# A Mamba scan whose C rows for the first batch are made inside the scan, one a step

## The chip, the cores and the metric

One core of a Trainium2 chip runs the whole program. The metric is device time in microseconds (us), the median of several runs. The engines are TensorE (PE in the profile; its weight loads are PEld), VectorE (DVE), ScalarE (ACT), GpSimd (POOL) and SyncE (SP, which issues the transfers). Each runs its own list of instructions in order and waits on semaphores for the others.

## The reference

Two batches of 512 positions with 512 features pass two blocks. Block 0 is an attention and a gated MLP with 4-bit quantised weights; block 1 is a selective state-space layer (Mamba) and a routed low-rank MLP. Only the state-space layer is touched by the change. Cut to what matters:

```python
proj = hidden_states @ W_in.T                   # 512 -> 2 x 1024
u, gate = split(proj, 2)
u = silu(causal_conv4(u) + conv_b)
dt, Bm, Cm = split(u @ Wx.T, [R, R + N])        # R = 32, N = 16
dt, Bm, Cm = rmsnorm(dt), rmsnorm(Bm), rmsnorm(Cm)
delta = softplus(dt @ Wdt.T + dt_bias)
# for every time step, channel d and state n:
state = exp(delta * A) * state + (delta * u) * B_t
y_t = sum_n(state * C_t)
y = (y + u * D_param) * silu(gate)
return y @ W_out.T
```

## The kernel before

Channels lie on the 128 partitions and the 512 positions of a batch along a row. A "group" k (or j) is one batch and one block of 128 channels: 16 groups, the first eight of batch 0. A "step" m of the scan is one group and one of the 16 states n, so m = 16 k + n runs from 0 to 255. All five engines are written as lists of instructions with semaphores, and the order in each list is set by hand: tables of step numbers (GATE_AT, CROW_AT, WO_AT, lines 106 to 108) say at which step a side job is put.

**Before the scan** the kernel goes over the groups j. PE projects the normalised input to u in two halves (`to_u`, L1491, eight float32 passes into bank j % 2); DVE convolves it out of that bank (`convolve`, L745 and three times L748); ACT applies SiLU (`silu_u`, L1190); PE multiplies by Wx (`to_ssm`, L1500), whose sums for batch b gather in bank 4 + b. Once batch 0 is through, ACT squares the sums (`squares`, L1199 and L1200), PE takes means (`mean_square`, L1508), ACT makes the root (`root`, L1205 and L1207, with table loads), DVE scales (`scaled_rows`, L759) and splits the B and C rows into three bf16 parts (`split`, twelve small instructions, L772 to L786). The step size of group 0 comes from `delta_in` (PE, L1531), `softplus` (ACT, L1233 to L1240) and `delta` (DVE, L792).

**C rows.** Each of the 16 C rows is broadcast to 128 partitions by a bf16 matmul (`c_rows`, L1521) and copied by ACT to the tile CR (`c_row`, L1214). For batch 0 PE makes them within the groups 13, 14 and 15, four each, through the banks 2 and 3, and the last four behind group 15; ACT copies the same numbers behind the SiLU of the same group. Then come the last `to_ssm`, the squares of batch 1, and a wait of ACT for all 16 copies. For batch 1 the rows are made one a step, at the steps 115 to 130, through bank 5.

**In the scan**, at step m: PE broadcasts a B row (`b_rows`, L1561, two banks); DVE multiplies it (`times_b`, L800, one step ahead) and runs the scan instruction (L807); ACT has made the decay, `exp(delta * A)`, straight into one of the banks 2 to 4 (L1267), at most three steps ahead; POOL multiplies the state with the C row (L1036), and PE adds these products up with an identity matmul (`sum_states`, L1568, four steps behind). DVE adds the skip term once a group (`gate`, L816) and POOL multiplies with the gate (`times_gate`, L1022) and makes delta * u for the next group (`times_u`, L1015). The side jobs are the gate's projection (`to_gate`, 64 pairs of passes, L1577, through bank 5, at the steps GATE_AT), its SiLU on ACT (`silu_gate`, L1222, a load of the SiLU table ahead of it, and the exponential's table after it, one step behind the last of each four), the root and split of batch 1, the step sizes of the next group (steps 8 to 13 of each), and the output projection of batch 0 (`out_scan`, L1586, at the steps WO_AT).

```python
GATE_AT = [GATE_FROM + q * (GATE_TO - GATE_FROM) // (NK * 4) for q in range(NK * 4)]   # 6 to 112
CROW_AT = {n: BU - NS + 3 + n for n in range(NS)}                                      # 115 to 130
WO_AT = [BU + 12 + 28 * (q // DC) + 3 * (q % DC) for q in range(TS_ * DC)]             # 140 to 245
```

Of the kernel before, what the change touches and what calls it, by code (L numbers as in the profile page):

```python
# [18 lines left out]
ACT = mybir.ActivationFunctionType  # L19
# [3 lines left out]
NB, S, E = 2, 512, 512  # L23
NT = NB * S // P
TS_ = S // P
# [73 lines left out]
DI, NS, RK, KC = 1024, 16, 32, 4  # L99
DC = DI // P  # L100
SP_ = 80
UNITS = DC * NB * NS
BU = DC * NS
NK = DC * NB
GATE_FROM, GATE_TO = 6, 112
GATE_AT = [GATE_FROM + q * (GATE_TO - GATE_FROM) // (NK * 4) for q in range(NK * 4)]
CROW_AT = {n: BU - NS + 3 + n for n in range(NS)}
WO_AT = [BU + 12 + 28 * (q // DC) + 3 * (q % DC) for q in range(TS_ * DC)]

NE, RR = 16, 64  # L110
LC = RR + NE
# [73 lines left out]
def build(nc, x, cst, wqkv, bqkv, w1, w2, w3, w_in, conv, wx, lnw, wdt, acol, w_out, base_w, base_b, lora_a, lora_b, out):  # L185
    ctx = ExitStack()
    with ctx:
# [10 lines left out]
        def bank(b, n=1, rows=P):  # L198
            return psum[0:rows, b * BANK:(b + n) * BANK]
# [68 lines left out]
        CR = at(R0 + 16384, NS * S).rearrange("p (n t) -> p n t", n=NS)  # L268
# [16 lines left out]
        CS = at16(52736, S, SP_)  # L285
# [5 lines left out]
        PICK = at16(small + 144, NS * P, SP_).rearrange("p (n m) -> p n m", n=NS)  # L291
# [154 lines left out]
        def _(dve):  # L446
# [347 lines left out]
            def times_b(m):  # L794
                dve.wait_ge(b_ps, m + 1)
                if m % NS == 0:
                    dve.wait_ge(du_done, m // NS + 1)
                if m >= 3:
                    dve.wait_ge(scan_done, m - 2)
                V.tensor_tensor(DB[:, m % 3, :], DU[:, m // NS % 2, :], bank(m % 2), ALU.mult).then_inc(dbu_done, 1)  # L800
# [41 lines left out]
            for m in range(UNITS):  # L842
                k, n = m // NS, m % NS
                if m + 1 < UNITS:
                    times_b(m + 1)
                scan(m)
                if k >= 1 and n == 3:
                    gate(k - 1)
                if k + 1 < NK and n == 13:
                    delta(k + 1)  # L850
                if m == 6:
                    scaled_rows(1)
                if m >= 8 and m % 2 == 0 and (m - 8) // 2 < 12:
                    split(1, (m - 8) // 2)
                for i in range(TS_):
                    if m == WO_AT[DC * i + DC - 1] + 4:
                        add_scan(i, bank(5))
            gate(NK - 1)
            statistics(3, 0)
# [66 lines left out]
        def _(pool):  # L926
# [97 lines left out]
            times_u(0)  # L1024
            for m in range(UNITS):
                b, n = m // BU, m % NS
                if n == 4 and m > NS:
                    times_gate(m // NS - 1)
                if n == 13 and m + NS < UNITS:
                    times_u(m // NS + 1)  # L1030
                if m < NS or BU <= m < BU + NS:
                    pool.wait_ge(c_ev, NS * b + n + 1)
                pool.wait_ge(scan_done, m + 1)
                if m >= GN:
                    pool.wait_ge(ysum, m - GN + 1)
                G_.tensor_tensor(G[:, m % GN, :], HS[:, m % 4, :], CR[:, n, :], ALU.mult).then_inc(g_done, 1)  # L1036
# [4 lines left out]
        def _(act):  # L1041
# [150 lines left out]
            def squares(b):  # L1192

                act.wait_ge(ssm_ps, b + 1)
                if b:
                    act.wait_ge(pn_done, b)
                    act.wait_ge(cs_done, b)
                    act.wait_ge(bs_done, b)
                A.activation(SQ, bank(4 + b)[0:SP_], ACT.Square).then_inc(sq_done, 1)  # L1199
                A.activation(SS, bank(4 + b)[0:SP_], ACT.Copy).then_inc(ss_ev, 1)  # L1200
# [8 lines left out]
            def c_row(b, n):  # L1209

                act.wait_ge(c_ps, NS * b + n + 1)
                if b:
                    act.wait_ge(g_done, BU - NS + n + 1)
                A.activation(CR[:, n, :], bank(5 if b else 2 + n % 2), ACT.Copy).then_inc(c_ev, 1)  # L1214

            def silu_gate(q):

# [24 lines left out]
            for j in range(NK):  # L1242
                silu_u(j)
                if j == DC:
                    squares(0)
                if j == DC + 2:
                    root(0)
                if j == NK - 3:
                    A.preload_act_table_set("natural_log_exp_and_others")
                    for part in range(3):  # L1250
                        softplus(0, part)
                if j >= NK - 3:
                    for n in range(4 * (j - NK + 3), 4 * (j - NK + 3) + 4):
                        c_row(0, n)
            A.preload_act_table_set("natural_log_exp_and_others")
            for n in range(12, NS):
                c_row(0, n)
            squares(1)
            act.wait_ge(c_ev, NS)
            SP_AT = (10, 11, 12)  # L1260
            for m in range(UNITS):
                k, n = m // NS, m % NS
                if n == 0:
                    act.wait_ge(d_done, k + 1)
                if m >= 3:
                    act.wait_ge(scan_done, m - 2)
                A.activation(bank(2 + m % 3), D[:, k % 2, :], ACT.Exp, scale=AC[:, NS * (k % DC) + n:NS * (k % DC) + n + 1])\  # L1267
                 .then_inc(da_done, 1)
                if m == 3:
                    A.preload_act_table_set("natural_log")  # L1270
                    root(1)
                    A.preload_act_table_set("natural_log_exp_and_others")
                if n in SP_AT and k + 1 < NK:
                    softplus(k + 1, SP_AT.index(n))
                for q in range(NK):
                    if m == GATE_AT[4 * q + 3] + 1:
                        silu_gate(q)
                        A.preload_act_table_set("natural_log_exp_and_others")
                for r in range(NS):
                    if m == CROW_AT[r] + 1:  # L1280
                        c_row(1, r)

            evac_ln(3)
            for i in range(NT):
# [12 lines left out]
        def _(pe):  # L1297
# [198 lines left out]
            def to_ssm(j):  # L1496

                b, c = divmod(j, DC)
                pe.wait_ge(u_done, j + 1)
                mm = T.matmul(bank(4 + b)[0:SP_], WX[:, c, :], U[:, b, c, :], start=(c == 0), stop=(c == DC - 1))  # L1500
                if c == DC - 1:
                    mm.then_inc(ssm_ps, 1)
# [6 lines left out]

            def c_rows(b, n):  # L1510

                pe.wait_ge(cs_done, b + 1)
                if n == 0:
                    pe.wait_ge(pick_done, 1)
                    if b:
                        pe.wait_ge(gs_done, NK)
                if b and n:
                    pe.wait_ge(c_ev, NS + n)
                elif n >= 2:
                    pe.wait_ge(c_ev, n - 1)  # L1520
                T.matmul(bank(5 if b else 2 + n % 2), PICK[:, n, :], CS, start=True, stop=True).then_inc(c_ps, 1)  # L1521

            def delta_in(k):
                b, c = divmod(k, DC)
# [7 lines left out]

            for j in range(NK):
                to_u(j, 0)
                if j >= NK - 3:
                    c_rows(0, 4 * (j - NK + 3))
                    c_rows(0, 4 * (j - NK + 3) + 1)
                to_u(j, 1)
                if j >= NK - 3:
                    c_rows(0, 4 * (j - NK + 3) + 2)  # L1540
                    c_rows(0, 4 * (j - NK + 3) + 3)
                if j:
                    to_ssm(j - 1)
                if j == DC + 1:
                    mean_square(0)
                if j == DC + 4:
                    delta_in(0)
            for n in range(12, NS):
                c_rows(0, n)
            to_ssm(NK - 1)  # L1550
            pe.wait_ge(conv_done, NK)
            pe.wait_ge(ld_wi, 16)

# [36 lines left out]
            for m in range(UNITS + 4):  # L1590
                if m < UNITS:
                    b_rows(m)
                if m >= 4:
                    sum_states(m - 4)
                if m < UNITS and m % NS == 8 and m // NS + 1 < NK:
                    delta_in(m // NS + 1)
                if m == 3:
                    mean_square(1)
                for q in range(NK * EC):
                    if m == GATE_AT[q]:  # L1600
                        to_gate(q // EC, q % EC)
                for n in range(NS):
                    if m == CROW_AT[n]:
                        c_rows(1, n)
                for q in range(TS_ * DC):
                    if m == WO_AT[q]:
                        if q == 0:
                            pe.wait_ge(ld_wo, 16)
                            pe.wait_ge(c_ev, NB * NS)
                        elif q % DC == 0:  # L1610
                            pe.wait_ge(x_scan, q // DC)
                        out_scan(q // DC, q % DC, bank(5))
# [84 lines left out]
```

## Time and profile before

| | us |
|---|---|
| median of 3 runs | 1441.65 (1438.78 to 1442.74) |
| the profiled execution's own time | 1443.57 |
| its span, first to last instruction | 1441.8 |
| PE busy | 1220.7 (85%) |
| DVE busy | 1172.5 (81%) |
| ACT busy | 813.1 (56%) |
| POOL busy | 555.4 (39%) |

The span goes over stages with different limits, so shares of the whole say little about one stage. The projection of the state-space layer begins at 705.7 us, the first instruction of the scan runs at 812.11, and its last one ends near 1287.

### The profile page before, as it was taken

The page shows a single profiled execution, that of the slowest core. Times are in us where ns is not written, and L with a number is a line of the kernel's source. Part 1 is how long each engine was busy: PE and PEld are TensorE (multiplying, and loading weights), DVE is VectorE, ACT ScalarE, POOL GpSimd, SP SyncE. Part 2 cuts the span into 40 slices and gives each one's busy share as a digit, 9 for nine tenths or more (in the row PEclk, how much of TensorE's full clock was granted, in tenths as well). Part 3 has the DMA queues.
Part 4 walks back from the last instruction along what each step waited for, and adds up shares of the span by engine and source line. Part 5 has one row for each costly group of instructions (what it writes and reads, how often), then busy time and mean ns, then how long its engine had stood idle before and what let it go on. Part 6 is the DMA issues. An engine that isn't in the chain of part 4 may idle for free.

```text
span 1441.8 us, 13461 instructions
## 1 busy us (share of the span) xinstructions
PE 1220.7 (85%) x3960; PEld 511.6 (35%) x3960; DVE 1172.5 (81%) x1586; ACT 813.1 (56%) x1007; POOL 555.4 (39%) x566
## 2 busy tenths in 40 slices
PE   6778888886678888978796889999889888878998
PEld 3433333331333333433342233333323332324643
DVE  7878888885999999996665599999999999973211
ACT  1148888887888888972114566676754444421110
POOL 0267577543000000000000277777777777860000
PEclk9959999999879999999897799999998999998799
DMA  6000000000000000200000000000100000020000
GB/s 255 1 1 2 2 2 2 1 2 1 15 30 15 30 12 0 74 0 27 33 1 0 0 1 0 0 1 1 58 1 1 0 1 0 1 81 19 8 22 29
DMA packets 17270, 26.22 MB, mean 18 GB/s; under 512 B 7504, under 2 KB 7760, under 8 KB 16944
## 3 DMA queue, kind: packets, MB, share of 16 engines
q1 hardware_dynamic: 17200, 25.37, 5.1%
q8 instruction: 33, 0.54, 0.2%
q14 instruction: 37, 0.30, 0.1%
HBM read 23.13 MB, written 2.10 MB: 17 GB/s over the span
## 4 chain that ended last, share of the span: by engine, by line
PE 34%; DVE 23%; issue 21%; POOL 13%; ACT 7%; DMA 1%; SPq 1%; POOLq 0%; DVEq 0%; ACTq 0%
POOL arena L1036 12%; DVE arena L641 5%; PE psum L1655 4%; PE psum L1568 4%; DVE arena L572 3%; DVE arena L807 3%; PE psum L1491 3%; PE psum L1348 3%; PE psum L1447 2%; PE psum L1377 2%; PE psum L1462 2%; PE psum L1318 2%; ACT arena L1114 2%; PE psum L1366 2%; PE psum L1304 1%
## 5 line engine op out<-in xcount | busy, mean ns | idle before, releaser
L1036 POOL TENSOR_TENSOR arena<-arena 128x512 f32<-128x512 f32 x256 | 327.0, 1282 | 115.5 <-DVE arena L807 105.5
L807 DVE TENSOR_TENSOR_SCAN arena<-psum,arena 128x512 f32<-128x512 f32 x256 | 311.5, 1217 | 1.1 <-issue 1.0
L1568 PE MATMUL psum<-arena 128*128 128x512 f32 x512 | 278.8, 626 | 34.4 <-POOL arena L1036 32.6
L1267 ACT ACTIVATE psum<-arena 128x512 f32<-128x512 f32 x256 | 175.3, 690 | 197.3 <-DVE arena L807 177.9
L1114 ACT ACTIVATE arena<-arena 128x1024 f32<-128x1024 f32 (+2 forms) x210 | 223.9, 1107 | 51.4 <-DVE arena L641 37.9
L641 DVE SCALAR_TENSOR_TENSOR arena<-arena 128x1024 f32<-128x1024 f32 (+2 forms) x182 | 207.1, 1190 | 0.0
L572 DVE TENSOR_REDUCE arena<-psum 128x1 f32<-128x512 f32 x256 | 169.8, 685 | 41.4 <-PE psum L1348 39.1
L800 DVE TENSOR_TENSOR arena<-arena,psum 128x512 f32<-128x512 f32 x256 | 170.7, 667 | 12.8 <-PE psum L1561 12.1
L1462 PE MATMUL psum<-arena 128*128 128x512 f32 (+1 forms) x352 | 163.8, 626 | 17.4 <-ACT arena L1149 17.4
L932 POOL TENSOR_TENSOR arena<-arena 128x4 f32<-128x4 f32 x8 | 8.9, 1114 | 396.1 <-DVE arena L465 396.1
L1065 ACT ACTIVATE arena<-psum 128x1024 f32<-128x1024 f32 x128 | 126.1, 1021 | 40.4 <-PE psum L1366 40.2
L949 POOL TENSOR_TENSOR arena<-arena 128x1024 f32<-128x1024 f32 x42 | 98.8, 2352 | 108.4 <-ACT arena L1102 108.4
L1568 PEld LDWEIGHTS psum<-arena 128*128 128x128 f32 x512 | 91.6, 195 | 131.0 <-POOL arena L1036 90.9
L1348 PE MATMUL psum<-arena 96*128 96x512 bf16 x256 | 104.2, 414 | 14.2 <-DVE arena L572 13.6
L1561 PE MATMUL psum<-arena 80*128 80x512 bf16 x256 | 100.8, 394 | 10.1 <-DVE arena L800 9.8
L1462 PEld LDWEIGHTS psum<-arena 128*128 128x128 f32 (+1 forms) x352 | 69.1, 199 | 109.0 <-issue 86.9
L1447 PE MATMUL psum<-arena 128*128 128x512 f32 (+1 forms) x176 | 86.1, 642 | 11.9 <-issue 8.9
L1366 PE MATMUL psum<-arena 98*128 98x512 bf16 x256 | 77.5, 386 | 17.2 <-ACT arena L1065 15.4
L1047 ACT ACTIVATE arena<-psum 128x512 f32<-128x512 f32 x32 | 19.1, 597 | 102.1 <-PE psum L1304 102.1
L1577 PE MATMUL psum<-arena 128*128 128x512 f32 x128 | 67.6, 610 | 5.3 <-ACT arena L1222 5.0
L1377 PE MATMUL psum<-arena 128*32 128x512 f32 x512 | 69.2, 612 | 0.1
L1586 PE MATMUL psum<-arena 128*128 128x512 f32 x128 | 63.2, 613 | 2.6 <-POOL arena L1022 2.2
(160 smaller groups left out, 1533.1 us busy)
## 6 DMA issues: line engine op xcount, KB each, us to landing
arena<-w SPq DMA_DIRECT2D x20, 256.0 KB, 3.0
arena<-w_in SPq DMA_DIRECT2D x2, 2048.0 KB, 8.1
arena<-w SPq DMA_DIRECT2D x1, 2752.0 KB, 18.0
arena<-x SPq DMA_DIRECT2D x2, 1024.0 KB, 8.9
arena<-arena SPq DMA_DIRECT2D x128, 1.0 KB, 1.7
arena<-w_out SPq DMA_DIRECT2D x1, 2048.0 KB, 9.0
arena<-lora_b SPq DMA_DIRECT2D x1, 2048.0 KB, 8.4
out<-arena SPq DMA_DIRECT2D x8, 256.0 KB, 2.0
```

Of the source, the lines that this page charges most:

```text
L572: V.tensor_reduce(MX[:, g % 2, t, j:j + 1], bank(n % 2), AXX, ALU.max, negate=True).then_inc(max_read, 1)
L641: V.scalar_tensor_tensor(acc, mark, step, acc, ALU.mult, ALU.add).then_inc(done, 2)
L800: V.tensor_tensor(DB[:, m % 3, :], DU[:, m // NS % 2, :], bank(m % 2), ALU.mult).then_inc(dbu_done, 1)
L807: V.tensor_tensor_scan(HS[:, m % 4, :], bank(2 + m % 3), DB[:, m % 3, :], 0.0, ALU.mult, ALU.add)\
L1036: G_.tensor_tensor(G[:, m % GN, :], HS[:, m % 4, :], CR[:, n, :], ALU.mult).then_inc(g_done, 1)
L1065: A.activation(PR[:, step % 3, 2 * q:2 * q + 2, :], bank(2 + 2 * q, 2).rearrange("p (j t) -> p j t", j=2), ACT.Exp, scale=HD ** -0.5)\
L1114: A.activation(like(MARK[:, t % NMARK], unit), src, ACT.Sign, scale=float(SIGNS[i][0]), bias=const("edge_bias", src.shape[0])[:, i:i + 1]) ...
L1267: A.activation(bank(2 + m % 3), D[:, k % 2, :], ACT.Exp, scale=AC[:, NS * (k % DC) + n:NS * (k % DC) + n + 1])\
L1348: T.matmul(bank(n % 2), QT[0:KROWS, g % 4, j, t * P:t * P + P], QT[0:KROWS, g % 4, REP, :], start=True, stop=True).then_inc(max_ps, 1)
L1447: mm = T.matmul(bank(6 + k % 2), HT[0:n, h, i * P:i * P + P], DQ3[0:n, h, :], start=(h == lo), stop=(h == hi - 1))
L1462: mm = T.matmul(bank(2 + 2 * w + b)[0:n], DQT[:, h % 2, w, c, 0:n], XNT[:, c, b * S:b * S + S], start=(c == 0), stop=(c == EC - 1))
L1568: T.matmul(bank(6 + k % 2), ident, G[:, m % GN, :], start=(n == 0), stop=(n == NS - 1)).then_inc(ysum, 1)
```

## The change

The rows 4 to 15 of batch 0 are made at the scan's steps 4 to 15 instead of ahead of it, through bank 5; the rows 0 to 3 stay ahead, two each behind the groups 14 and 15. The last `to_ssm` goes to step 1 on PE, the squares of batch 1 to step 2 on ACT, its means to step 16 on PE, its root to step 18, its `scaled_rows` to step 24 and its splits to the steps 26 to 37, one a step (they were in the scan already, at the steps 3, 6 and every second one from 8 to 30). The gate products begin at step 20 instead of 6 and still end at 110. POOL's product with the gate moves from the fifth to the thirteenth step of a group, the output projection of batch 0 by three to six steps. DVE gets one explicit wait for the last two SiLUs.

```diff
-GATE_FROM, GATE_TO = 6, 112
+GATE_FROM, GATE_TO = 20, 112
-CROW_AT = {n: BU - NS + 3 + n for n in range(NS)}
-WO_AT = [BU + 12 + 28 * (q // DC) + 3 * (q % DC) for q in range(TS_ * DC)]
+CROW_AT = {(0, n): n for n in range(4, NS)}
+CROW_AT.update({(1, n): BU - NS + 3 + n for n in range(NS)})
+WO_AT = [BU + 18 + 27 * (q // DC) + 3 * (q % DC) for q in range(TS_ * DC)]
...
                 if m % NS == 0:
                     dve.wait_ge(du_done, m // NS + 1)
+                if m < 2:
+                    dve.wait_ge(u_done, NK - 1 + m)
...
-                if m == 6:
+                if m == 24:
                     scaled_rows(1)
-                if m >= 8 and m % 2 == 0 and (m - 8) // 2 < 12:
-                    split(1, (m - 8) // 2)
+                if 26 <= m < 38:
+                    split(1, m - 26)
                 for i in range(TS_):
-                    if m == WO_AT[DC * i + DC - 1] + 4:
+                    if m == WO_AT[DC * i + DC - 1] + 3:
                         add_scan(i, bank(5))
...
-                if n == 4 and m > NS:
+                if n == 12 and m > NS:
                     times_gate(m // NS - 1)
...
-                A.activation(CR[:, n, :], bank(5 if b else 2 + n % 2), ACT.Copy).then_inc(c_ev, 1)
+                A.activation(CR[:, n, :], bank(2 + n % 2 if NS * b + n < 4 else 5), ACT.Copy).then_inc(c_ev, 1)
...
-                if j >= NK - 3:
-                    for n in range(4 * (j - NK + 3), 4 * (j - NK + 3) + 4):
-                        c_row(0, n)
+                if j >= NK - 2:
+                    for n in range(2):
+                        c_row(0, 2 * (j - NK + 2) + n)
             A.preload_act_table_set("natural_log_exp_and_others")
-            for n in range(12, NS):
-                c_row(0, n)
-            squares(1)
-            act.wait_ge(c_ev, NS)
+            act.wait_ge(c_ev, 4)
...
-                if m == 3:
+                if m == 2:
+                    squares(1)
+                if m == 18:
                     A.preload_act_table_set("natural_log")
                     root(1)
...
-                for r in range(NS):
-                    if m == CROW_AT[r] + 1:
-                        c_row(1, r)
+                for b, r in itertools.product(range(NB), range(NS)):
+                    if m == CROW_AT.get((b, r), -9) + 1:
+                        c_row(b, r)
...
             def c_rows(b, n):
-                pe.wait_ge(cs_done, b + 1)
+                at_ = NS * b + n
                 if n == 0:
+                    pe.wait_ge(cs_done, b + 1)
                     pe.wait_ge(pick_done, 1)
-                    if b:
-                        pe.wait_ge(gs_done, NK)
-                if b and n:
-                    pe.wait_ge(c_ev, NS + n)
-                elif n >= 2:
-                    pe.wait_ge(c_ev, n - 1)
-                T.matmul(bank(5 if b else 2 + n % 2), PICK[:, n, :], CS, start=True, stop=True).then_inc(c_ps, 1)
+                if at_ == 2 or at_ == 3 or at_ >= 5:
+                    pe.wait_ge(c_ev, at_ - 1 if at_ < 4 else at_)
+                if at_ == 4:
+                    pe.wait_ge(sq_done, NB)
+                    pe.wait_ge(ss_ev, NB)
+                if at_ == NS:
+                    pe.wait_ge(gs_done, NK)
+                T.matmul(bank(2 + n % 2 if at_ < 4 else 5), PICK[:, n, :], CS, start=True, stop=True).then_inc(c_ps, 1)
...
             for j in range(NK):
                 to_u(j, 0)
-                if j >= NK - 3:
-                    c_rows(0, 4 * (j - NK + 3))
-                    c_rows(0, 4 * (j - NK + 3) + 1)
                 to_u(j, 1)
-                if j >= NK - 3:
-                    c_rows(0, 4 * (j - NK + 3) + 2)
-                    c_rows(0, 4 * (j - NK + 3) + 3)
                 if j:
                     to_ssm(j - 1)
...
-            for n in range(12, NS):
-                c_rows(0, n)
-            to_ssm(NK - 1)
+                if j >= NK - 2:
+                    for n in range(2):
+                        c_rows(0, 2 * (j - NK + 2) + n)
...
-                if m == 3:
+                if m == 1:
+                    to_ssm(NK - 1)
+                if m == NS:
+                    pe.wait_ge(c_ev, NS)
                     mean_square(1)
...
-                for n in range(NS):
-                    if m == CROW_AT[n]:
-                        c_rows(1, n)
+                for b, n in itertools.product(range(NB), range(NS)):
+                    if m == CROW_AT.get((b, n)):
+                        c_rows(b, n)
```

## Rows read from the trace of the kernel before

**Rows 1.** Windows by stage: stretch, its length, busy time and count by engine, granted clock, DMA share, GB/s.

```profile
764.90:812.10 47.20, 29.05 (x52) 9.73 (x51) 16.62 (x25) 19.01 (x31) 1.26 (x1) 0.72 0.00 0
...
850.00:900.00 50.00, 45.82 (x110) 16.78 (x108) 49.56 (x61) 31.77 (x43) 37.34 (x28) 1.00 0.00 0
...
1027.00:1056.00 29.00, 24.80 (x70) 9.38 (x69) 29.00 (x35) 21.45 (x37) 22.91 (x19) 0.99 0.00 1
```

**Rows 2.** Timeline of PE, 758 to 832: start, length, engine, line, operation, idle time before and its releaser.

```profile
764.91 3.60 PE L1491 MATMUL psum<-arena 128*128 128x512 f32 x4
768.34 0.60 PE L1521 MATMUL psum<-arena 80*128 80x512 bf16 x2
...
779.11 1.07 PE L1521 MATMUL psum<-arena 80*128 80x512 bf16 x2 [8.45 <-ACT arena L1214]
...
785.61 1.88 PE L1491 MATMUL psum<-arena 128*128 128x512 f32 x4
...
803.56 1.07 PE L1521 MATMUL psum<-arena 80*128 80x512 bf16 x2 [4.49 <-ACT arena L1214]
```

**Rows 3.** Timeline of DVE, 758 to 832.

```profile
770.81 0.81 DVE L745 TENSOR_SCALAR arena<-psum,arena 128x512 f32<-128x512 f32 x1
...
787.53 0.81 DVE L745 TENSOR_SCALAR arena<-psum,arena 128x512 f32<-128x512 f32 x1 [13.56 <-PE psum L1491]
...
790.62 0.68 DVE L792 TENSOR_TENSOR arena<-arena 128x512 f32<-128x512 f32 x1
799.11 0.81 DVE L745 TENSOR_SCALAR arena<-psum,arena 128x512 f32<-128x512 f32 x1 [7.81 <-PE psum L1491]
...
812.11 1.22 DVE L807 TENSOR_TENSOR_SCAN arena<-psum,arena 128x512 f32<-128x512 f32 x1
```

**Rows 4.** Timeline of ACT, 758 to 832.

```profile
774.00 0.63 ACT L1190 ACTIVATE arena<-arena 128x512 f32<-128x512 f32 x1 [5.53 <-DVE arena L748]
774.65 1.28 ACT L1249 ACT_TABLE_LOAD   x1
775.95 0.69 ACT L1233 ACTIVATE arena<-psum,arena 128x512 f32<-128x512 f32 x1
...
778.39 1.06 ACT L1214 ACTIVATE arena<-psum 128x512 f32<-128x512 f32 x2
...
811.33 2.73 ACT L1267 ACTIVATE psum<-arena 128x512 f32<-128x512 f32 x4
```

**Rows 5.** Timeline of PE in the gate stretch, 878 to 912.

```profile
896.89 0.38 PE L1561 MATMUL psum<-arena 80*128 80x512 bf16 x1
897.11 1.02 PE L1568 MATMUL psum<-arena 128*128 128x512 f32 x2
897.97 1.02 PE L1577 MATMUL psum<-arena 128*128 128x512 f32 x2
...
901.21 1.12 PE L1577 MATMUL psum<-arena 128*128 128x512 f32 x2 [1.13 <-ACT arena L1222]
```

**Rows 6.** Timeline of DVE in the gate stretch, 878 to 912.

```profile
899.01 1.22 DVE L807 TENSOR_TENSOR_SCAN arena<-psum,arena 128x512 f32<-128x512 f32 x1
...
900.72 1.22 DVE L807 TENSOR_TENSOR_SCAN arena<-psum,arena 128x512 f32<-128x512 f32 x1
902.59 0.69 DVE L800 TENSOR_TENSOR arena<-arena,psum 128x512 f32<-128x512 f32 x1 [0.64 <-PE psum L1561]
```

**Rows 7.** Timeline of DVE, 810 to 860.

```profile
820.09 1.22 DVE L807 TENSOR_TENSOR_SCAN arena<-psum,arena 128x512 f32<-128x512 f32 x1 [1.04 <-issue]
```

**Rows 8.** Timeline of DVE, 827 to 870: two of the twelve splits.

```profile
841.76 0.95 DVE L781 COPY arena<-arena 16x512 bf16<-16x512 bf16 x1
...
846.31 0.28 DVE L783 COPY arena<-arena 16x512 bf16<-16x512 bf16 x1
```

**Rows 9.** Timeline of DVE in the stretch of the output products, 1060 to 1110.

```profile
1086.21 0.69 DVE L800 TENSOR_TENSOR arena<-arena,psum 128x512 f32<-128x512 f32 x1 [0.82 <-PE psum L1561]
```

**Rows 10.** Windows of 5 us: the granted clock in the column after POOL.

```profile
842.00:847.00 5.00, 4.38 (x7) 1.74 (x8) 4.91 (x7) 2.83 (x4) 3.75 (x4) 0.66 0.01 2
```

## The prediction, made before the changed kernel had run

> **What bounds the kernel now.** I read the stages first, by the busy time of each engine in stretches [rows 1]. In the gate stretch VectorE (DVE) works 49.56 of 50 us, and in the stretch where the second batch's C rows are made 29.00 of 29: the scan is bound by DVE, one multiplication by B and one scan a step, 1.71 us from one scan's start to the next (899.01 and 900.72) [rows 6]. So a microsecond inside the scan is only lost or won if it lengthens or shortens DVE's own chain. The 47.20 us ahead of it (764.90 to 812.10) are another matter: TensorE (PE) 29.05, DVE 16.62, ScalarE (ACT) 19.01 us busy, POOL next to nothing. Nothing is saturated there; engines wait in turn.
>
> PE's order shows who waits [rows 2]. After the first half of the projection of j = 13 it makes two C rows (768.34) and then stands 8.45 us until ACT has copied row 0 out of its bank. ACT copies only after the SiLU of j = 13, a table load and the softplus of the first step: the first two copies begin at 778.39 [rows 4]. The same happens for j = 14 and 15, 4.50 and 4.49 us. PE holds the next projection behind these waits, so DVE is idle 13.56 us before the convolution of j = 14 and 7.81 before that of 15 [rows 3]. Then come four more C rows, the last Wx product, the squares of the second batch, and the first scan at 812.11.
>
> **The new order before the scan, step by step.** Up to 768.34 nothing differs. At the higher clock a float32 matmul is two passes of 0.43 us (L1568: 897.11 to 897.97, 0.86 a pair [rows 5]); the lower clock gives 0.86 a pass (764.91 to 768.34 for four [rows 2]). The C rows at 768.34 already ran at the higher level, 0.60 us for two overlapping ones.
> - PE: second half of projection 13, four passes, 1.72: 770.06. Wx product of j = 12, 0.86: 770.92. Projection 14, eight passes, 3.43: 774.35. DVE began convolution 14 0.20 us after the last pass (785.61 plus 1.72, against 787.53 [rows 2, 3]), so now at 774.55: **13.0 us** earlier.
> - PE: the Wx product of 13 waits for the SiLU begun at 774.00, 0.63 long [rows 4], and ends at 775.5; two C rows, 0.43: 775.9; projection 15: 779.35; convolution 15 at 779.55. DVE's sum for the first step, 0.68 us [rows 3], starts when the softplus ends at 778.39 and is over by 779.2, in time. That is 19.6 us earlier than 799.11, **6.6 more**.
> - ACT: from the start of a convolution to its SiLU 3.19 us (770.81 to 774.00 [rows 3, 4]): SiLU of 15 from 782.74 to 783.4; two C copies, 1.06: 784.4; a table load, 1.28: 785.7; first exponential to first scan 0.78 (811.33 to 812.11): 786.5. Against 812.11 that is **25.6 us**, 6.0 of them here.
>
> Off this path: the SiLU of 14 has its table at 779.7 (778.39 plus 1.28) and its copies done by 781.4; POOL's product for the first step needs DVE's sum (779.2) and is done near 780.5; times_b's new wait for the last SiLU (783.4) ends before the first exponential. All wait behind ACT's 785.7. The last Wx product, now behind the second B row, and the squares, now behind the third exponential, must only be ready for step 18. SP's next load still waits for the last gate product, which stays at step 110.
>
> What could spoil it is PE's clock. Were both projections at the lower level, each would take 3.43 us more: at the bad end 25.6 less 6.9, 18.7. I keep 25.6, as PE runs from 764.91 to 779.35 with no wait over 0.3 us, and in the trace it fell back only behind waits of over a microsecond. Above 25.6 I allow 0.5.
>
> On the table load a page speaks against this path. Behind the load of 1.28 us at 774.65 the next function ran at 775.95, as the softplus that ended by 778.39 shows [rows 4]: load and four functions fit between 774.63 and 778.39. The Trainium skill, ScalarE: Activation LUTs, section "What ACT_TABLE_LOAD costs", states a drain of about 1380 ns beside the load of 1283 ns for every switch. By it the path would be 1.4 us longer, and the gain of this stage 24.2. The trace agrees on the load and shows no room for the drain; the row decides.
>
> **The twelve C rows inside the scan.** One row a step is one pass of 0.22 us on PE (L1561 of the same form, 896.89 to 897.11 [rows 5]) and one copy of 0.53 on ACT (1.06 for two). The nearest row is the same pattern in the second batch: 16 rows, one a step, in the stretch from 1027.00, with the softplus among them, and DVE without a gap [rows 1]. I take nothing. The cover is ACT, 21.45 of 29 us busy, and PE, 24.80 of 29. If it is gone, one copy a step stands ahead of the next exponential: 12 x 0.53 = 6.4, the upper bound; a gain is excluded, since DVE's own work stays the same.
>
> The root of the second batch, moved from step 3 to 18, holds ACT for three loads and two functions; DVE waited 1.04 us for it at 820.09 [rows 7]. The exponentials run equally far ahead at step 18, so the wait moves: nothing, between -1.0 and +1.0.
>
> **The gate products, packed closer.** 64 pairs of passes in 92 steps instead of 106. PE's step is 0.22 + 0.86, and a pair adds 0.86: 1.60 us before, 1.68 after, against DVE's 1.71. That still fits, but one bank holds the gate, and PE must wait for ACT's SiLU (with its load) before the next group of four. Where that group begins one step later, PE waited 1.13 us and DVE 0.64 behind it (901.21, 902.59 [rows 5, 6]). By the list of steps this happens 4 times before; DVE stood still twice, 1.3 in all, since at the other two it had a split or a sum to do. After, it happens 8 times (behind 24, 30, 47, 53, 70, 76, 93, 99). By the same test six have 0.6 us of such work on DVE, two (70, 76) don't: 1.3. At 55, 78 and 101 a further pair follows at once, 1.94 us of PE against 1.71: 0.7 in all. That is 2.0, so **0.7 more** than before; bounds: -1.3 (no wait at all) and 8 x 0.64 + 0.7 - 1.3 = +4.5.
>
> **The splits**, one a step (26 to 37) instead of every second. A 16 x 512 copy took 0.95 us at 841.76, with POOL behind its extra product, and 0.28 at 846.31 [rows 8]; two of the twelve were held this way, 0.67 each. Now POOL's two extra products (steps 28 and 29) lie inside the stretch, and I take one more: **0.7**; bounds -1.3 and 12 x 0.67 - 1.3 = +6.7.
>
> POOL's product with the gate moves next to its product for the next step; that one waits for DVE's sum anyway, and the states' products before it have 0.4 us a step to spare: nothing; bounds -1 and +2. The output products shift by three to six steps: DVE stands three times among them (0.82 at 1086.21 [rows 9] is a typical one), which the same number of products at nearly the same spacing leaves as it is; nothing, bounds -2 and +2. The tail is unchanged.
>
> **Sum.** 25.6 - 0.7 - 0.7 = 24.2 us. The profiled execution took 1443.57 (a span of 1441.8 and 1.8 around it, which the change doesn't touch): 1419.4. It lies 1.9 above the median of the runs, 1441.65, so the median becomes **1417.5**.
>
> **The rivals.**
> 1. *PE becomes the bound in the gate stretch.* After a handover PE has only 0.03 us a step to catch up. For: 1.68 of 1.71. Against: DVE's sums of every sixteenth step and the splits, and PE's own handover waits shrink when it is late. If PE's waits at handovers (eight of 1.1) all reached DVE: 8.8, plus 0.7, less 1.3: 8.2 instead of 0.7, so 1425. Chance 0.12.
> 2. *DVE and POOL shut each other out in the splits.* For: the copy of 0.95. Against: ten of twelve ran free. With all twelve held, +6.7 instead of 0.7: 1423.5. The Trainium skill, SBUF — State Buffer, states that the two share a port pair as an exclusive lock held for a whole instruction; the trace's 0.95 agrees in kind. Chance 0.07.
> 3. *The gain is given back by the C rows*: PE, waiting for a copy, withholds B rows from DVE. For: the waits of 8.45 [rows 2]. Against: the second batch's stretch. 1417.5 + 6.4 = 1424. Chance 0.04.
> 4. *Slower: the lower clock holds through the start of the gate stretch.* With no gate products until step 20, PE idles more, and in one stretch of 5 us the granted clock was 0.66 [rows 10], which is 1.2 GHz for part of it. At 1.2 GHz a step with gates is 3.36 us, 1.65 more than DVE's: from 15 such steps on, the change loses. Over 26 steps, 43 us: 1460. Against: that fall was over within the stretch, and the clock was 1.00 from 850 to 900 [rows 1]. Chance 0.03.
> 5. *The early start changes nothing*, as something else releases the scan at 812 (about 1441). Against: each of its inputs is traced above. Chance 0.02.
>
> **How the numbers follow.** My forecast has 0.72, with its own range 1412 to 1424. Rivals 1 to 3 reach to 1428, and what lies beyond (4, 5 and overlaps of 1 and 2) has under 0.2: range 1412 to 1428. A measurement here can tell about 0.3%, 4.3 us. Faster 0.95, same 0.02, slower 0.03.
>
> **What would show it.** The convolution of j = 14 near 774.5 and the first scan near 786.5, counted from a projection that begins at 705.7; PE without a wait over a microsecond in between. C rows in the first sixteen steps with DVE idle by 1 us at most until step 16; a wait of about a microsecond at step 19. Then two to five waits of 0.3 to 0.7 us in the gate stretch. Wrong: a first scan after 793, more than 8 us of idle DVE within the scan, or a granted clock under 0.9 across steps 20 to 60.

## The result, and the profile after

The changed kernel takes 1425.86 us (median of 5 runs, 1423.9 to 1430.75) against 1441.65: a ratio of 0.9894, 95% interval 0.9871 to 0.9917. The direction was forecast, and the time lies in the stated range of 1412 to 1428. It lies outside the forecast's own part of it, 1412 to 1424, in the part that was held open for the rivals 1 to 3. The size, 24.2 us forecast and 15.8 measured, was missed. The page of the profiled execution (1425.86 us), span and busy time by engine:

```profile
span 1424.0 us, 13435 instructions
...
PE 1209.7 (85%) x3960; PEld 508.1 (36%) x3960; DVE 1177.5 (83%) x1586; ACT 812.7 (57%) x1007; POOL 556.6 (39%) x566
```

Its own time is 17.7 us below that of the execution shown before (which lay 1.9 above its median; this one lies on it). Four distances add up to it: the first convolution of the stage begins 1.0 us earlier (nothing that the change touches); from there to the first scan 77.2 us instead of 102.7, so 25.5 gained; from the first to the last scan start 482.1 us instead of 473.3, so **8.8 lost**; behind the scan nothing.

**Ahead of the scan** the timeline of DVE (start, length, engine, line, operation, idle time and releaser) answers to [rows 3]:

```profile
769.85 0.81 DVE L746 TENSOR_SCALAR arena<-psum,arena 128x512 f32<-128x512 f32 x1
...
773.60 0.81 DVE L746 TENSOR_SCALAR arena<-psum,arena 128x512 f32<-128x512 f32 x1 [0.58 <-PE psum L1493]
...
778.72 0.81 DVE L746 TENSOR_SCALAR arena<-psum,arena 128x512 f32<-128x512 f32 x1 [0.40 <-PE psum L1493]
...
785.62 1.22 DVE L810 TENSOR_TENSOR_SCAN arena<-psum,arena 128x512 f32<-128x512 f32 x1 [1.97 <-ACT psum L1267]
```

From convolution 13 to 14 it is 3.75 us where [rows 3] had 16.72, and the first scan comes 6.90 us behind convolution 15 instead of 13.00. ACT, as in [rows 4]:

```profile
773.05 0.63 ACT L1193 ACTIVATE arena<-arena 128x512 f32<-128x512 f32 x1 [5.53 <-DVE arena L749]
...
777.55 1.28 ACT L1193 ACT_TABLE_LOAD   x1
...
782.45 1.07 ACT L1217 ACTIVATE arena<-psum 128x512 f32<-128x512 f32 x2
783.54 1.28 ACT L1258 ACT_TABLE_LOAD   x1
784.83 1.91 ACT L1267 ACTIVATE psum<-arena 128x512 f32<-128x512 f32 x3
```

This is the forecast chain: SiLU of 13, a table of its own for the SiLU of 14, the last two copies, and behind them a load of 1.28 us, with the first exponential directly after it (783.54 plus 1.28 is 784.82; it starts at 784.83). PE, as in [rows 2]:

```profile
774.65 0.60 PE L1525 MATMUL psum<-arena 80*128 80x512 bf16 x2
775.09 3.60 PE L1493 MATMUL psum<-arena 128*128 128x512 f32 x8
779.52 1.09 PE L1502 MATMUL psum<-arena 128*80 128x512 f32 x2 [0.84 <-ACT arena L1193]
...
787.48 0.45 PE L1559 MATMUL psum<-arena 80*128 80x512 bf16 x1 [3.37 <-DVE arena L803]
788.40 2.05 PE L1566 MATMUL psum<-arena 128*128 128x512 f32 x2 [0.47 <-POOL arena L1039]
```

No wait for a copy is left where 8.45, 4.50 and 4.49 us stood; the 0.84 is for a SiLU. PE's longest wait, 3.37 us, comes later: with the first four B rows made, it waits for DVE's first steps, and the next pair of passes takes 2.05 us instead of 1.02, the lower clock level. Windows of the changed kernel (stretch, length, busy time by engine, granted clock, DMA share, GB/s): the stage before the scan, the scan's first steps, and the gate stretch.

```profile
763.70:785.60 21.90, 18.45 (x41) 6.76 (x40) 16.95 (x25) 11.59 (x17) 1.27 (x1) 0.92 0.00 0
786.00:800.00 14.00, 12.05 (x26) 4.60 (x27) 13.62 (x17) 9.46 (x17) 9.61 (x8) 0.76 0.00 0
871.00:990.00 119.00, 112.14 (x283) 46.49 (x284) 114.30 (x134) 85.62 (x112) 89.31 (x71) 1.00 0.00 1
```

PE is busy 18.45 of 21.90 us where it was 29.05 of 47.20 [rows 1]. In the gate stretch DVE is no longer busy throughout: 114.30 of 119 us, against 117.94 in the same stretch before.

**In the scan** the time went to two places. The groups of DVE's instructions from first to last scan (line, form, count, then busy time, mean ns, idle time before them and its releasers):

```profile
L803 DVE TENSOR_TENSOR arena<-arena,psum 128x512 f32<-128x512 f32 x254 | 168.4, 663 | 8.0 <-PE psum L1559 6.6
L793 DVE TENSOR_TENSOR arena<-arena 128x512 f32<-128x512 f32 x15 | 13.8, 917 | 0.0
```

The idle time of `times_b` was 4.3 us before and is 8.0; in waits that the view puts down to PE's B rows it was 3.5 and is 6.6. And the sum that makes the next group's step size (L792 before, L793 now), 667 ns each time before, takes 917 on average: 3.7 us more, although nothing in it was edited. Eleven of the fifteen take 1.00 to 1.04 us, the others 0.66 or 0.67. DVE around one of the long ones:

```profile
998.30 1.21 DVE L810 TENSOR_TENSOR_SCAN arena<-psum,arena 128x512 f32<-128x512 f32 x1
999.43 1.02 DVE L793 TENSOR_TENSOR arena<-arena 128x512 f32<-128x512 f32 x1
1000.37 0.67 DVE L803 TENSOR_TENSOR arena<-arena,psum 128x512 f32<-128x512 f32 x1
```

and POOL at the same time:

```profile
997.41 1.26 POOL L1025 TENSOR_TENSOR arena<-arena 128x512 f32<-128x512 f32 x1
998.64 1.26 POOL L1039 TENSOR_TENSOR arena<-arena 128x512 f32<-128x512 f32 x1
```

The sum could start at 999.43. POOL has put its product with the gate (L1025) at 997.41, so its state product (L1039) runs until 999.90, and the sum ends 0.35 us late. Before, that product ended before the sum came.

### The profile page after: what moved, and what is told of

It reads as the page before. It is cut to its first block, busy times and chain, and to the rows that moved or that the text cites. A ratio compares the mean times of both kernels' runs of the same rounds, so it can differ in the third digit from the quotient of the medians.

```text
span 1424.0 us, 13435 instructions
## 1 busy us (share of the span) xinstructions
PE 1209.7 (85%) x3960; PEld 508.1 (36%) x3960; DVE 1177.5 (83%) x1586; ACT 812.7 (57%) x1007; POOL 556.6 (39%) x566
## 4 chain that ended last, share of the span: by engine, by line
PE 35%; DVE 24%; issue 21%; POOL 11%; ACT 7%; SPq 1%; DMA 1%; DVEq 0%; POOLq 0%; ACTq 0%
POOL arena L1039 10%; DVE arena L810 4%; DVE arena L642 4%; PE psum L1566 4%; PE psum L1656 4%; DVE arena L573 3%; PE psum L1464 3%; PE psum L1350 3%; PE psum L1493 3%; PE psum L1449 3%; PE psum L1379 2%; PE psum L1320 2%; ACT arena L1117 2%; PE psum L1368 2%; PE psum L1640 1%
## 5 line engine op out<-in xcount | busy, mean ns | idle before, releaser
L1039 POOL TENSOR_TENSOR arena<-arena 128x512 f32<-128x512 f32 x256 | 327.6, 1285 | 115.8 <-DVE arena L810 103.3
L1566 PE MATMUL psum<-arena 128*128 128x512 f32 x512 | 277.6, 624 | 35.8 <-POOL arena L1039 34.4
L803 DVE TENSOR_TENSOR arena<-arena,psum 128x512 f32<-128x512 f32 x256 | 169.7, 663 | 8.5 <-PE psum L1559 7.1
L1575 PE MATMUL psum<-arena 128*128 128x512 f32 x128 | 67.6, 610 | 10.2 <-ACT arena L1225 9.8
L925 DVE TENSOR_TENSOR arena<-arena,psum 128x512 f32<-128x512 f32 x8 | 5.5, 688 | 72.3 <-PE psum L1656 72.3
```

Source lines behind the costliest of these rows:

```text
L1566: T.matmul(bank(6 + k % 2), ident, G[:, m % GN, :], start=(n == 0), stop=(n == NS - 1)).then_inc(ysum, 1)
```

## The experiments

The measure is the distance from the first to the last scan start, and the length of each group of 16 steps, from one scan start to the one 16 steps on, worked out from DVE's timelines (us; the groups 9 to 15 in one column; distances to 0.1 us, as the timeline merges the last two scans):

```
                     distance    0     1     2     3     4     5     6     7     8    9-15
before                 473.3   32.95 34.46 29.41 29.16 28.98 28.66 29.41 28.67 28.66  202.95
changed                482.1   28.61 34.97 34.37 30.30 31.13 29.00 30.40 29.00 29.04  205.25
changed, again         483.5   28.62 34.97 34.37 30.29 31.13 29.00 30.38 29.00 29.05  206.64
product at 9th step    481.3   28.60 35.33 37.58 29.94 31.14 28.81 30.04 28.66 28.66  202.56
before, product 13th   482.2   32.94 35.10 29.41 29.34 29.08 29.01 29.75 29.01 34.03  204.54
gate list              477.0   28.60 34.88 33.31 29.02 29.27 29.01 29.27 29.00 29.60  205.02
C rows alone           482.4   28.01 34.99 34.37 30.30 31.13 29.00 30.38 29.01 29.05  206.13
both repairs           474.4   28.65 34.54 32.97 28.66 28.91 28.87 28.93 28.66 28.66  205.50
both, splits spread    472.4   28.01 33.14 34.01 29.52 28.92 28.86 28.93 28.66 29.10  203.24
```

(Groups 0 to 2 before hold the splits at other steps.)

**POOL's product moved away again.**

```diff
-                if n == 12 and m > NS:
+                if n == 8 and m > NS:
                     times_gate(m // NS - 1)
```

> The changed kernel, with POOL's product with the gate at the ninth step of a group instead of the thirteenth. In the changed kernel the distance from the first to the last scan start is 482.1 us, 8.8 more than before, although DVE has the same work. Theory A: with that product at the thirteenth step, POOL's next state product ends 0.25 to 0.35 us behind the point at which DVE wants to make its sum (the delta line), and DVE is held by it, in 15 groups. Then here the sum takes 667 ns again instead of 917, each group is 0.34 us shorter, and the distance falls by about 5 us to 477. Rival B: the sum's longer time is only taken out of another wait, or has to do with the splits; then the distance stays within 1 us of 482. Rival C: the product at the ninth step comes before its SiLU for the first group and holds POOL and with it the scan there: a loss of over 1 us in the second group.

The time was 1425.8 us (1418.11 to 1427.09), 0.9883 of before (0.9842 to 0.9925). DVE's groups in the scan:

```profile
L803 DVE TENSOR_TENSOR arena<-arena,psum 128x512 f32<-128x512 f32 x254 | 168.8, 664 | 11.0 <-PE psum L1559 9.9
...
L793 DVE TENSOR_TENSOR arena<-arena 128x512 f32<-128x512 f32 x15 | 9.9, 663 | 0.0
...
L760 DVE SCALAR_TENSOR_TENSOR arena<-arena 80x512 f32<-80x512 f32 x1 | 1.5, 1491 | 0.0
```

The sum is back at 662 ns, and the groups 7 and 8 take 28.66 us, as before: theory A holds for the sum. Yet the distance fell by 0.8 us only, which is what rival B had named as its sign. Its ground, that the sum's time is only taken out of another wait, is not what the groups 7 and 8 show; the 3.8 us that the sum gave back were lost elsewhere. At its new place the product meets `scaled_rows` (L760, step 24), which takes 1.49 us instead of 0.72. That is not rival C, which had the product wait for its SiLU and the second group lose over 1 us; it lost 0.4. The larger loss is in group 2, 3.2 us, in two waits of DVE for a B row:

```profile
869.62 0.69 DVE L803 TENSOR_TENSOR arena<-arena,psum 128x512 f32<-128x512 f32 x1 [1.59 <-PE psum L1559]
...
873.46 0.69 DVE L803 TENSOR_TENSOR arena<-arena,psum 128x512 f32<-128x512 f32 x1 [2.02 <-PE psum L1559]
```

PE's timeline ahead of them:

```profile
860.51 0.39 PE L1559 MATMUL psum<-arena 80*128 80x512 bf16 x1 [0.95 <-DVE arena L803]
...
862.68 0.39 PE L1559 MATMUL psum<-arena 80*128 80x512 bf16 x1 [0.92 <-DVE arena L803]
863.08 2.07 PE L1566 MATMUL psum<-arena 128*128 128x512 f32 x2
```

PE had waited three times for DVE, 0.97 us at 854.87, then 0.95 and 0.92, and then a pair of passes takes 2.07 us instead of 1.02: the lower clock level, with a granted clock of 0.65 from 860 to 870. The prediction had read from the trace of before that the clock fell back only behind waits of over a microsecond; here it fell behind three shorter ones. The four timed runs spread over 9 us. Whether the new place brings this on or it is this execution's chance stays open; the next runs use the tenth step.

**The same part alone, in the kernel before.**

```diff
-                if n == 4 and m > NS:
+                if n == 12 and m > NS:
```

> The kernel before, with that one part of the change alone: POOL's product with the gate at the thirteenth step instead of the fifth. Theory A: the distance from the first to the last scan start grows by 15 x 0.34 = 5 us, from 473.3 to about 478.4, the sum's mean from 667 to about 917 ns, and the front stays as it is: the time rises by 5 us. Rival B: unchanged within 1 us.

It took 1451.91 us, 1.0083 of before (1.0053 to 1.0114): a loss clear of the noise. The sum (count; shortest, median, longest in ns):

```profile
L792 DVE TENSOR_TENSOR arena<-arena x16: 664/998/1009, 788.6 to 1260.1; 128x512 f32<-128x512 f32 x16
```

So the sum is held without any other part of the change, 3.5 us in all (13.52 busy against 10.01 in the scan). The expected 5 was too much: it took the whole 0.34 for all fifteen, while eleven are held, one of them for half of it. The rest comes from a place that no theory had named, on DVE and then PE:

```profile
1079.75 0.69 DVE L800 TENSOR_TENSOR arena<-arena,psum 128x512 f32<-128x512 f32 x1 [5.27 <-PE psum L1561]
```

```profile
1077.24 2.05 PE L1586 MATMUL psum<-arena 128*128 128x512 f32 x2 [5.32 <-POOL arena L1022]
```

The output projection began at step 140 and needs the product of group 7 with its gate, which stands at step 140 now. PE waited 5.3 us for it, with the B rows queued behind. Group 8, where this stands, is 5.4 us longer, so the two places make up the whole 8.9 us of the distance. In the changed kernel, with the output projection six steps later, DVE waits 0.44 us there.

**No one-step handovers in the gate stretch.**

```diff
-GATE_AT = [GATE_FROM + q * (GATE_TO - GATE_FROM) // (NK * 4) for q in range(NK * 4)]
+GATE_STEP = [5 if q in (1, 2, 7, 12) else 6 for q in range(NK)]
+GATE_AT = [GATE_FROM + sum(GATE_STEP[:q]) + o for q in range(NK)
+           for o in ((0, 1, 2, 3) if GATE_STEP[q] == 5 else (0, 1, 3, 4))]
```

> The changed kernel, with the 64 gate pairs between the same steps 20 and 110, but placed by a list that leaves at least two steps from the last pair of a group of four to the first of the next (eight of fifteen have one step in the changed kernel). Theory D (handovers): the five waits of DVE behind PE in steps 48 to 112, 3.1 us in all, go; the groups 3, 4 and 6 lose 0.5 to 1.8 us each, the distance falls by 2 to 3 us to about 479.5. Rival E (density): PE has the same number of pairs in the same steps and is simply too full; the waits only move, and the sum over the groups 3 to 6 stays within 0.7 us.

1421.01 us, 0.9858 of before (0.9824 to 0.9892); distance 477.0. The groups 3, 4 and 6 lose 4.3 us together, more than expected, with the same 64 pairs between the same two steps: theory D holds, and density by itself (E) falls. `times_b` between 871 and 990 us had waited 4.7 us in the changed kernel and has now, with PE busier than there (112.14):

```profile
L804 DVE TENSOR_TENSOR arena<-arena,psum 128x512 f32<-128x512 f32 x66 | 43.6, 661 | 0.3
```

```profile
871.00:990.00 119.00, 115.34 (x294) 48.21 (x293) 118.66 (x140) 89.11 (x118) 92.28 (x75) 1.00 0.00 1
```

What these waits were, in the changed kernel's DVE timeline:

```profile
882.97 0.69 DVE L803 TENSOR_TENSOR arena<-arena,psum 128x512 f32<-128x512 f32 x1 [0.63 <-PE psum L1559]
...
926.65 0.69 DVE L803 TENSOR_TENSOR arena<-arena,psum 128x512 f32<-128x512 f32 x1 [0.64 <-PE psum L1559]
...
928.88 0.69 DVE L803 TENSOR_TENSOR arena<-arena,psum 128x512 f32<-128x512 f32 x1 [0.41 <-PE psum L1559]
...
989.13 0.69 DVE L803 TENSOR_TENSOR arena<-arena,psum 128x512 f32<-128x512 f32 x1 [0.96 <-PE psum L1559]
```

Four of the six in that stretch; the others are 0.41 and 0.65. Those at 926.65 and 938.65 are the two handovers that the prediction left uncovered (behind the steps 70 and 76). The one at 882.97 is behind step 47, which it had called covered by the sum of step 45. ACT shows why it isn't:

```profile
878.93 0.69 ACT L1267 ACTIVATE psum<-arena 128x512 f32<-128x512 f32 x1 [1.83 <-DVE arena L793]
879.64 1.28 ACT L1225 ACT_TABLE_LOAD   x1
880.93 0.60 ACT L1225 ACTIVATE arena<-psum 128x512 f32<-128x512 f32 x1
```

```profile
881.59 1.12 PE L1575 MATMUL psum<-arena 128*128 128x512 f32 x2 [1.25 <-ACT arena L1225]
```

The exponential of step 48 opens a new group and waits for that very sum (idle 1.83, released by L793), so the SiLU behind it comes as much later as DVE does. The sum covers nothing there.

The other three, 0.41 at 898.16 and 928.88 and 0.96 at 989.13, stand at steps in which PE also makes the next group's step-size product (`delta_in`), the last with a gate pair beside it. That alone does not bring a wait: with the gate list `delta_in` and a pair fall together too, at the steps 72 and 104, and DVE waits 0.11 and 0.12 us there. In the changed kernel a one-step handover (behind the steps 53, 70 and 99) comes shortly ahead each time and leaves PE late. What follows such a handover is seen in DVE's scans behind the wait at 898.16:

```profile
898.76 1.22 DVE L810 TENSOR_TENSOR_SCAN arena<-psum,arena 128x512 f32<-128x512 f32 x1
...
900.70 1.22 DVE L810 TENSOR_TENSOR_SCAN arena<-psum,arena 128x512 f32<-128x512 f32 x1
...
902.64 1.22 DVE L810 TENSOR_TENSOR_SCAN arena<-psum,arena 128x512 f32<-128x512 f32 x1
```

The steps are 1.94 us long instead of 1.71, the 1.94 that the prediction gave PE for a step with a pair. Each holds a wait of 0.12 us, too short for the view to print; there are eight of them in this stretch.

**The C rows alone, without the squares.**

```diff
+            to_ssm(NK - 1)
             pe.wait_ge(conv_done, NK)
...
-                if m == 1:
-                    to_ssm(NK - 1)
...
+            squares(1)
             act.wait_ge(c_ev, 4)
...
-                if m == 2:
-                    squares(1)
```

> The changed kernel, with the second batch's last Wx product and its squares back ahead of the scan, as they were; only the twelve C rows move. It shows how the front's 25.6 us divide. By the chain of ACT the squares (two functions, 1.15 us) then stand between the table load and the first exponential, and nothing else is later: the first scan comes 1.0 to 1.4 us later, the rest, over 24 us, is the C rows'. Rival: the product and the squares also held PE and DVE, so the first scan comes 3 us or more later.

1428.22 us (1421.96 to 1433.39), 0.9927 of before (0.9896 to 0.9958). From the first convolution to the first scan it is 78.15 us, 1.0 more than in the changed kernel, as expected. ACT:

```profile
778.36 1.28 ACT L1258 ACT_TABLE_LOAD   x1
779.65 0.59 ACT L1202 ACTIVATE arena<-psum 80x512 f32<-80x512 f32 x1
780.15 0.58 ACT L1203 ACTIVATE arena<-psum 80x512 f32<-80x512 f32 x1
780.62 2.74 ACT L1268 ACTIVATE psum<-arena 128x512 f32<-128x512 f32 x4
```

The two squares stand between the load and the first exponentials and cost about their own time; PE and DVE are not held, so the rival of 3 us or more falls. So 24.6 of the 25.5 us belong to the C rows, and one to the squares.

**Both repairs, and the spacing of the splits.** The list above with the product at the tenth step (`n == 9`); then the same with

```diff
-                if 26 <= m < 38:
-                    split(1, m - 26)
+                if m >= 26 and m % 2 == 0 and (m - 26) // 2 < 12:
+                    split(1, (m - 26) // 2)
```

and the changed kernel once more.

> The changed kernel with both repairs: POOL's product with the gate at the tenth step of a group (between the fifth of before and the thirteenth of the change; at the ninth it met a VectorE instruction with two SBUF inputs at step 24), and the list of gate pairs without one-step handovers. Theory (POOL holds the sum: 5.1 us; handovers in the gate stretch: about 5 us): the sum's mean is near 667 ns, the groups 5, 7 and 11 take 28.66 us, and the distance from the first to the last scan falls from 482.1 to 472, 1.3 below that of before, so the front's 25.5 us arrive whole: about 1415.5 us. Rival: PE is full in the gate stretch, and what is freed at one place is lost at the next, or to PE's lower clock as in the ninth-step run; the distance stays at 476 or more, the time at 1420 or more.

> The kernel of the run with both repairs, with the twelve splits at every second step from 26 to 48, as they were spaced before, instead of one a step. The prediction gave the closer spacing a cost of 0.7 us. By the profile of the changed kernel the twelve take 7.5 us against 7.6 before, so the spacing should be worth nothing: the distance within 0.7 us of the run with both repairs. Rival: DVE's slower steps leave PE idle there and its clock falls; then this run shows no granted clock under 0.9 between 850 and 880 us and is up to 4 us shorter in some executions.

> The changed kernel once more, on the chip of the two runs above, for comparison. The distance from the first to the last scan is 482.1 us in its first profile. If PE's clock falls at other places in this execution, single groups differ by up to 4 us while the groups 5, 7, 8 and 11 again take 29.0 us; the run's ratio to before again lies near 0.989.

Both repairs: 1416.29 us (1408.97 to 1420.5), 0.9819 (0.9791 to 0.9846). With the splits spread: 1414.4 (1412.55 to 1414.41), 0.9814 (0.9794 to 0.9834). The changed kernel: 1427.16, 0.9900 (0.9880 to 0.9920). The first two beat both the kernel before and the changed one. DVE with both repairs, in the scan:

```profile
L804 DVE TENSOR_TENSOR arena<-arena,psum 128x512 f32<-128x512 f32 x254 | 168.6, 664 | 5.7 <-PE psum L1560 5.0
...
L794 DVE TENSOR_TENSOR arena<-arena 128x512 f32<-128x512 f32 x15 | 9.9, 662 | 0.0
```

The sum takes 662 ns, the groups 3, 4 and 6 are shorter than before by 0.1 to 0.5 us each, and the distance falls to 474.4: 7.7 of the 8.8 us are back. Expected were 472; the missing 2.4 lie in the groups 9 to 15, where the output projection runs: six steps with a wait there are 5.2 us longer than plain ones, against 2.9 in three such steps of the changed kernel. The granted clock was 0.90 between 1050 and 1100 (the gate stretch, for comparison, at full clock):

```profile
871.00:990.00 119.00, 116.78 (x298) 48.97 (x297) 118.67 (x141) 89.22 (x118) 93.45 (x76) 1.00 0.00 1
1050.00:1100.00 50.00, 45.06 (x100) 16.77 (x100) 47.73 (x56) 21.26 (x32) 37.00 (x30) 0.90 0.00 1
```

Spreading the splits gains nothing that can be told: the groups 0 to 3 take 124.7 us against 124.8, and the ratios agree within their intervals. The shorter distance, 472.4, comes from the groups 9 to 15, which its order of splits doesn't touch. The rival named for this run was a clock that falls in the splits. It fell in several executions, with either spacing: to 0.83 between 840 and 850 us in both profiles of the changed kernel, to 0.86 between 850 and 862 with both repairs, to 0.66 in 5 us of the kernel before [rows 10]; with the splits spread it stayed at 1.00 from 829 to 878. But DVE waited for nothing at these places, so the fall cost no time there; only in the ninth-step run did it bring the two waits shown above. In its second profile the changed kernel repeats its groups 0 to 8 to 0.02 us; only 9 to 15 differ, by 1.4. Which of the waits for the output products come, and why the clock falls in one execution and not in another, stays open.

## Why the prediction was right and where it failed

- *What bounds the kernel*: right. Every loss in the scan is a lengthening of DVE's chain, and the stage before it was one of waits.
- *The front, 25.6 us*: right, 25.5, and step by step: 13.0, 6.5 and 6.1 for the three parts against 13.0, 6.6 and 6.0. PE kept the higher clock level from the convolution of 13 to the second pair of B rows (0.92 granted over the stage). The table load cost 1.28 us and no drain could be seen behind it, as before: the page ScalarE: Activation LUTs of the Trainium skill, section "What ACT_TABLE_LOAD costs", would have put 1.4 us more into this path; the trace decides.
- *C rows inside the scan, nothing*: nearly right, 0.6 us. DVE waited 0.21 and 0.18 us in the first steps for a B row, while PE was still at the lower clock (0.76 from 786 to 800). The prediction had wanted no PE wait of over a microsecond up to the first scan and got the one of 3.37, which begins ahead of it. With the C rows at the same steps, but the lower clock over about 7 us behind the first scan instead of 9, group 0 took 28.01 us in two other runs against 28.61 here, without these waits. Rival 3 fell: DVE lost 0.6 us here, not 6.4.
- *The root, moved, nothing*: right, the same 1.04 us wait stands at step 19 (at 820.5 now).
- *POOL's product with the gate, "nothing; bounds -1 and +2"*: **the step that failed.** It counted POOL's own slack and who waits for POOL, and left out that DVE's sum is held while POOL's product runs. Measured 3.7 us, outside the bounds; undone, the sum is back at 662 ns, and done alone, at 998 in the median.
- *The gate products, 0.7 us*: the mechanism was right, the size was not: 4.2 us more than before, near the upper bound of 4.5. Against a plain step of 1.71 us, the six steps with a long wait (3.7 us of waits) lose 4.3 us and the eight with a wait of 0.12 lose 1.8; before, two long and two short ones lost 2.0. A wait costs about 0.1 us more than its length, as DVE's instructions overlap by that much when none waits. Two errors: the sum of step 45 doesn't cover a handover into a new group, so three handovers reach DVE and cost 2.2 us, where two were forecast at 1.3; and the steps behind handovers, in which a late PE has a pair or `delta_in` to do, cost 3.9, where 0.7 was forecast. Rival 1 had named that lateness ("0.03 us a step to catch up"), and its 8.2 us were too much; that PE is too full by itself fell with the gate list, where PE did the same work between the same steps and the waits went.
- *The splits, 0.7 us*: nothing. The twelve take 6.7 us against 6.9 before (7.5 and 7.6 with `scaled_rows`): three are held, by 0.3 to 0.5 us, where two were held by 0.67. Their spacing told nothing. Rival 2 looked for DVE and POOL shutting each other out here, all twelve held; the place where it cost time was the sum.
- *The output products, nothing*: 2.5 us of waits against 2.3 before, right; but in the changed kernel's second profile the same groups took 1.4 us more, so this part is the least steady.

3.7 for the sum, 4.2 for the gate, 0.6 in the first steps and 0.1 behind the output products make 8.6 of the 8.8 us. Of the prediction's own signs of being wrong, one came: DVE is idle for 9.4 us within the scan, where it allowed 8 (5.7 before). The time of 1425.86 is close to rival 1's 1425, which is luck: 3.7 us of the loss lie at the sum, which no rival had named. Rivals 4 and 5 fell: the granted clock was 1.00 from 850 to 880, and the first scan came 25.5 us sooner.

## What to carry to other kernels

Moving work off a stage that waits paid nearly in full here, where the engine that bounds the next stage has no part in it: 24.6 us came from twelve small matmuls and copies that stood in two queues, and 0.6 went in the steps that took them up. When a step is moved on an engine off the critical path, ask not only who waits for it, but what the bounding engine runs at that moment and whether the two can run side by side. And when a side job shares one buffer between two engines, its density counted less here than the distance of its handovers: leave the other engine the steps it needs.

## What the runs showed of the hardware

VectorE's sum of two SBUF tiles took 1.00 to 1.04 us instead of 0.67 when POOL was in the middle of a product, and `scaled_rows`, also with two SBUF tiles, 1.49 instead of 0.72 (step 24 of the ninth-step run), while `times_b`, with one operand in PSUM, kept its 663 ns beside the same products. The Trainium skill, SBUF — State Buffer, section "Who interferes with whom", states that a DVE instruction with two SBUF inputs contends with a GpSimd instruction that reads SBUF, and that one with at most one such input does not, unless it runs in a mode that uses both of DVE's port pairs. Its section "SBUF: two separate sides" states that whichever starts first has the shared pair for its whole instruction. The trace agrees: the sum that could start at 999.43 ended at 1000.45, which is 0.55 us after POOL's product and nearly its own length of 0.67.
